# Shared units moved behind the routed loop of a mixture-of-experts kernel, and the low part of the shared weights moved to VectorE

## The diff under test

The low part of the shared weights (`w_shared[:, LO]`, two halves) is made by VectorE, not by GpSimd, and ScalarE makes both high halves earlier. Units 9 to 15 all stand behind the last routed item. The combination of blocks 0 to 2 (ScalarE's weighing, VectorE's adds) moves from behind the loop to behind units 12, 13 and 14 in those engines' programs. Around the first pair, TensorE turns its slots after unit 7's down projection and not ahead of it, VectorE makes `xt_lo` of it ahead of adding the shared block, and `weigh_choices` moves from behind both stagings to ahead of the first.

```diff
--- before.py
+++ after.py
@@ -52,6 +52,7 @@
     SINGLES = (E - 1) // 2 * 2
     PAIR_TILES = (SLOT_TILES - SINGLES) // 2
     ROUTED = PAIR_TILES + SINGLES
+    LAST_UNIT = BLOCKS * CHUNKS - 1
     SLOTS = SLOT_TILES * P
     LAST_START = float((SLOT_TILES - 1) * P)
     GROUP = N // W
@@ -62,15 +63,10 @@
 
 
     FRONT = 9
-    SHARED_AFTER = {3: 1, 7: 1, 11: 1}
     ITEMS = [("S", u) for u in range(FRONT)]
     for r in range(ROUTED):
         ITEMS.append(("P" if r < PAIR_TILES else "T", r))
-        for _ in range(SHARED_AFTER.get(r, 0)):
-            ITEMS.append(("S", sum(k == "S" for k, _ in ITEMS)))
-    while sum(k == "S" for k, _ in ITEMS) < BLOCKS * CHUNKS:
-        ITEMS.append(("S", sum(k == "S" for k, _ in ITEMS)))
-    assert sum(k == "S" for k, _ in ITEMS) == BLOCKS * CHUNKS
+    ITEMS.extend(("S", u) for u in range(FRONT, BLOCKS * CHUNKS))
 
     FIRST = [sum(2 if k == "P" else 1 for k, _ in ITEMS[:i]) for i in range(len(ITEMS) + 1)]
     ITEM_OF = {item: i for i, item in enumerate(ITEMS)}
@@ -278,6 +274,8 @@
         COUNT_AFTER, CODES_AFTER = 2, 6
         TURN_AFTER = {("S", 1): 1, ("S", 7): 2, ("P", PAIR_TILES // 2): 3}
 
+        COMBINE_AFTER = {LAST_UNIT - 3: 0, LAST_UNIT - 2: 1, LAST_UNIT - 1: 2}
+
         BY_VECTOR = [3, 5]
 
         def block_tiles(b):
@@ -417,12 +415,6 @@
             nc.gpsimd.iota(tile_start[:, :, :], [[P, SLOT_TILES], [0, GROUPS]], base=0, channel_multiplier=0,
                            **loose).then_inc(const_ready, 1)
 
-            for half in range(2):
-                pool.wait_ge(w_hi_ready, half + 1)
-                nc.gpsimd.tensor_tensor(shared_half(w_shared[:, LO, :], half), shared_half(raw[:, SHARED, :], half),
-                                        shared_half(w_shared[:, HI, :].bitcast(F32), half),
-                                        ALU.subtract).then_inc(w_lo_ready, 1)
-
             def gather(m):
                 if m >= SLOT_RING:
                     pool.wait_ge(xt_turned, item_of_tile(m - SLOT_RING) + 1)
@@ -660,9 +652,6 @@
                     count_picks()
                 if kind == "S" and n == CODES_AFTER:
                     sum_codes()
-                if (kind, n) == ("S", FRONT - 1):
-                    turn_slots(0)
-                    pe.wait_ge(experts_ready, 1)
                 if kind != "S" and n + 1 < ROUTED:
                     turn_slots(n + 1)
                 if kind != "S":
@@ -673,6 +662,9 @@
                     down(i - 2)
                 if i >= 1 and ITEMS[i - 1][0] != "T":
                     down(i - 1)
+                if (kind, n) == ("S", FRONT - 1):
+                    turn_slots(0)
+                    pe.wait_ge(experts_ready, 1)
             down(len(ITEMS) - 1)
 
         @block.scalar
@@ -700,13 +692,13 @@
                     .then_inc(mod_hi_ready, 1)
 
             take_rows(0)
-            take_rows(1)
             act.wait_ge(shared_in, 16)
             round_shared(0)
+            take_rows(1)
+            round_shared(1)
             take_rows(2)
             round_rows(0)
             take_rows(4)
-            round_shared(1)
             act.wait_ge(shifted_ready, 2)
             nc.scalar.activation(soft[:, :, :], soft[:, :, :], ACT.Exp).then_inc(exp_ready, 1)
             nc.scalar.preload_act_table(ACT.Silu)
@@ -742,6 +734,14 @@
                 at = m % Y_RING
                 nc.scalar.activation(y_row[:, at:at + 2, :], p_y[:, 0:2 * H].rearrange("p (n h) -> p n h", h=H),
                                      ACT.Copy).then_inc(y_taken, 1)
+
+            def weigh_firsts(b):
+                if b == 0:
+                    act.wait_ge(weights_ready, 1)
+                act.wait_ge(pairs_in[b][0], 16)
+                for t in range(b * BLOCK_TILES, (b + 1) * BLOCK_TILES):
+                    nc.scalar.activation(pair_in[0][:, t, :], pair_in[0][:, t, :], ACT.Copy,
+                                         scale=weight[:, 0, t:t + 1]).then_inc(first_weighed, 1)
 
             def copy_hidden(r):
                 k = r - PAIR_TILES
@@ -777,13 +777,9 @@
                     copy_hidden(ITEMS[i - 1][1])
                 if i >= 1 and ITEMS[i - 1][0] == "P":
                     take_y_pair(ITEMS[i - 1][1])
-
-            act.wait_ge(weights_ready, 1)
-            for b in range(BLOCKS):
-                act.wait_ge(pairs_in[b][0], 16)
-                for t in range(b * BLOCK_TILES, (b + 1) * BLOCK_TILES):
-                    nc.scalar.activation(pair_in[0][:, t, :], pair_in[0][:, t, :], ACT.Copy,
-                                         scale=weight[:, 0, t:t + 1]).then_inc(first_weighed, 1)
+                if kind == "S" and n in COMBINE_AFTER:
+                    weigh_firsts(COMBINE_AFTER[n])
+            weigh_firsts(BLOCKS - 1)
 
         @block.vector
         def _(dve):
@@ -834,9 +830,17 @@
                 nc.vector.tensor_tensor(mod_lo[:, cols], p_turned[b][:, :], mod_hi[:, cols].bitcast(F32),
                                         ALU.subtract).then_inc(mod_lo_ready, 1)
 
+            def low_shared(half):
+                dve.wait_ge(w_hi_ready, half + 1)
+                nc.vector.tensor_tensor(shared_half(w_shared[:, LO, :], half), shared_half(raw[:, SHARED, :], half),
+                                        shared_half(w_shared[:, HI, :].bitcast(F32), half),
+                                        ALU.subtract).then_inc(w_lo_ready, 1)
+
+            low_shared(0)
             take_rows(3)
             low_rows(0)
             take_rows(5)
+            low_shared(1)
 
             HALVES = [slice(at, at + TILES // 2) for at in (0, TILES // 2)]
 
@@ -1046,6 +1050,11 @@
                 return nc.vector.tensor_tensor(acc[:, block_tiles(b), :], acc[:, block_tiles(b), :],
                                                pair_in[0][:, block_tiles(b), :], ALU.add)
 
+            def combine(b):
+                added = add_seconds(b)
+                after(marked(added[-1]))
+                add_firsts(b).then_inc(combined, 1)
+
             second_choice(first_choice())
             experts = []
             for i, (kind, n) in enumerate(ITEMS):
@@ -1054,6 +1063,8 @@
                     gated(h)
                 if kind == "P":
                     gated(h + 1)
+                if (kind, n) == ("S", FRONT - 1):
+                    slots_low(0)
                 if i >= 1 and ITEMS[i - 1][0] == "S" and ITEMS[i - 1][1] % CHUNKS == CHUNKS - 1:
                     shared_add(ITEMS[i - 1][1] // CHUNKS)
                 if (kind, n) == ("S", 2):
@@ -1070,13 +1081,12 @@
                 if (kind, n) in TURN_AFTER:
                     low_rows(TURN_AFTER[kind, n])
                 if (kind, n) == ("S", FRONT - 2):
+                    weigh_choices()
                     dve.wait_ge(experts_ready, 1)
                     experts.extend(experts_of(0, 2))
                     stage_low(0, experts[0])
                 if (kind, n) == ("S", FRONT - 1):
-                    slots_low(0)
                     stage_low(1, experts[1])
-                    weigh_choices()
                 if kind != "S":
                     if n + 1 < ROUTED:
                         slots_low(n + 1)
@@ -1085,10 +1095,8 @@
                         stage_low(n + 2, experts[n + 2])
                 if i >= 2 and ITEMS[i - 2][0] == "T":
                     take_y_single(ITEMS[i - 2][1])
-            for b in range(BLOCKS - 1):
-                added = add_seconds(b)
-                after(marked(added[-1]))
-                add_firsts(b).then_inc(combined, 1)
+                if kind == "S" and n in COMBINE_AFTER:
+                    combine(COMBINE_AFTER[n])
             for half in range(2):
                 dve.wait_ge(s_y_summed, BLOCKS + half)
                 at = half * HALF * H
```

## What the kernel has to compute

```python
# x: (8, 256, 128), cond: (8, 128); H = 128, DFF = 512, 7 routed experts, top 2
ys = cond * H ** -0.5
d = rsqrt(einsum('bi,io->bo', ys * ys, w * w) + 1e-8)
flat = (einsum('bsi,io->bso', x * ys[:, None, :], w) * d[:, None, :]).reshape(-1, H)

def swiglu(flat, gate_w, up_w, down_w):
    return silu(flat @ gate_w.T) * (flat @ up_w.T) @ down_w.T

out = swiglu(flat, shared_gate, shared_up, shared_down)
probs = softmax(flat @ router_w.T)
top_vals, top_idx = top_k(probs, 2)
top_vals = top_vals / (top_vals.sum(-1, keepdims=True) + 1e-9)
combine = sum(one_hot(top_idx, 7) * top_vals[..., None], axis=1)
for e in range(7):
    routed += combine[:, e:e+1] * swiglu(flat, routed_gate[e], routed_up[e], routed_down[e])
return x + (out + routed).reshape(x.shape)
```

## Baseline

| what | us |
|---|---|
| median of 3 runs | 174.63 (174.16 to 176.18) |
| profiled execution, its own time | 175.57 |
| its span | 172.7 |
| PE busy | 150.3 (87%) |
| DVE busy | 110.8 (64%) |
| ACT busy | 89.1 (52%) |
| POOL busy | 85.8 (50%) |
| first matmul of the shared expert (unit 0) starts | 13.02 |
| first matmul of the first pair item starts | 43.05 |
| first matmul of unit 12 starts | 148.79 |
| last scatter is issued by GpSimd | 154.66 |
| first read of `pair_rows` is issued | 157.13 |

### Its profile

The page is one execution under the profiler, slowest core; times in us unless marked ns, Lnnn a source line. Parts: engine busy times, 40 slices in busy tenths (PEclk is TensorE's granted clock), DMA queues, the critical chain, the costliest instruction groups (busy, mean ns, idle before and its releaser), DMA issues.

```text
span 172.7 us, 3420 instructions
## 1 busy us (share of the span) xinstructions
PE 150.3 (87%) x1153; PEld 140.0 (81%) x1153; DVE 110.8 (64%) x288; ACT 89.1 (52%) x152; POOL 85.8 (50%) x109
## 2 busy tenths in 40 slices
PE   7878899885989999999998999979999899989300
PEld 6876788873999999999998999969999788878300
DVE  5638789967975762766637655466657686332594
ACT  7475322054545663666736666355567776422460
POOL 7923000047714777757777377775577723430000
PEclk9999999999999999999999999999999999999965
DMA  4999999001110112111111111122021200003983
GB/s 110 295 391 335 386 328 363 19 14 47 46 32 21 46 53 59 46 37 52 51 46 60 35 46 46 49 62 47 15 66 42 54 26 24 26 30 117 258 249 122
DMA packets 14336, 17.91 MB, mean 104 GB/s; under 512 B 1712, under 2 KB 10032, under 8 KB 14320
## 3 DMA queue, kind: packets, MB, share of 16 engines
q1 hardware_dynamic: 11888, 12.72, 22.9%
q0 software_dynamic: 2432, 4.99, 10.1%
HBM read 13.11 MB, written 4.59 MB: 103 GB/s over the span
## 4 chain that ended last, share of the span: by engine, by line
PE 73%; DVE 7%; DMA 4%; issue 4%; ACT 2%; SPq 1%; POOL 1%; DVEq 0%; POOLq 0%
PE p_y L615 17%; PE p_gate L511 7%; PE p_s L598 6%; PE p_gate L512 6%; PE p_gate L513 6%; PE p_up L513 6%; PE p_up L511 6%; PE p_up L512 6%; DMA pair_in<-pair_rows 3%; PE p_y L624 3%; PE p_x L567 2%; DVE acc L1039 2%; PE p_x L506 2%; PE p_h L578 2%; DMA pair_rows<-y_row,dst_row 1%
## 5 line engine op out<-in xcount | busy, mean ns | idle before, releaser
L1001 DVE TENSOR_TENSOR hidden<-silu,p_up 128x512 f32<-128x512 f32 x54 | 36.9, 686 | 31.5 <-PE p_up L513 25.9
L729 ACT ACTIVATE silu<-p_gate 128x512 f32<-128x512 f32 x54 | 32.2, 599 | 47.5 <-PE p_gate L513 45.1
L435 POOL DMA_INDIRECT pair_rows<-y_row,dst_row x38 | 38.4, 1011 | 31.8 <-ACT y_row L743 12.6
L429 POOL DMA_INDIRECT slot_in<-mod_rows,src_row x38 | 37.4, 984 | 33.7 <-DVE dst_row L993 22.4
L1015 DVE TENSOR_TENSOR staged<-raw,staged 128x256 fp32r<-128x256 f32 x88 | 31.6, 420 | 14.3 <-ACT staged L722 14.3
L615 PE MATMUL p_y<-wt_down,hidden 128*128 x256 | 31.2, 275 | 0.0
L615 PEld LDWEIGHTS p_y<-wt_down,hidden 128*128 128x128 f32 x256 | 30.1, 192 | 0.3
L722 ACT ACTIVATE staged<-raw 128x1024 fp32r x22 | 23.2, 1057 | 2.0 <-issue 0.8
L511 PE MATMUL p_gate<-xt_hi,staged 128*128 128x256 f32 x64 | 19.3, 302 | 3.8 <-issue 3.7
L513 PE MATMUL p_up<-xt_lo,staged 128*128 128x256 f32 x64 | 18.1, 283 | 0.0
L511 PE MATMUL p_up<-xt_hi,staged 128*128 128x256 f32 x64 | 18.1, 283 | 0.0
(11 more groups left out here) (193 smaller groups left out, 246.6 us busy)
## 6 DMA issues: line engine op xcount, KB each, us to landing
raw<-weights SPq DMA_DIRECT2D x8, 512.0 KB, 8.0
pair_in<-pair_rows SPq DMA_DIRECT2D x8, 256.0 KB, 5.3
wt_down<-weights SPq DMA_DIRECT2D x1, 1792.0 KB, 15.4
x_sb<-x_t SPq DMA_DIRECT2D x4, 256.0 KB, 6.4
mod_rows<-rows SPq DMA_DIRECT2D x2, 512.0 KB, 10.3
out<-acc SPq DMA_DIRECT2D x3, 256.0 KB, 2.8
slot_in<-mod_rows,src_row POOLq DMA_INDIRECT x38, 2.5
pair_rows<-y_row,dst_row POOLq DMA_INDIRECT x38, 2.3
```

What stands on the lines that cost most here:

```text
L429: nc.gpsimd.indirect_dma_start(slot_in[:, m % SLOT_RING, :], None, mod_rows[:, :], bass.IndirectOffsetOnAxis(src_row[:, m:m + 1], 0)).then ...
L435: nc.gpsimd.indirect_dma_start(pair_rows[:, :], bass.IndirectOffsetOnAxis(dst_row[:, m:m + 1], 0), y_row[:, m % Y_RING, :], None).then_inc ...
L729: nc.scalar.activation(silu[:, h % 2, :], p_gate[h % 2][:, :], ACT.Silu).then_inc(silu_ready, 1)
L1001: nc.vector.tensor_tensor(hidden[:, h % HIDDEN_RING, :], silu[:, h % 2, :], p_up[h % 2][:, :], ALU.mult)\
```

## Timing with the edit

Faster: a run takes 4.1% less time than it did.

The changed kernel took 168.38 us (median of 5 runs, 167.17 to 172.08) against 175.58 us before, measured beside it (174.16 to 177.07). The ratio is 0.9587, 95% interval 0.9498 to 0.9676: 4.1% faster, 7.2 us by the medians. The forecast was 167.0 us, range 164.8 to 169.8.

The account below looks back on a forecast made before the run. TensorE bounds the kernel to the last routed item, then the scattered-row reads and VectorE's combination set the end. Reads 10.3 us sooner (3.4 plus 6.9), span 7.7 less at 165.0, giving 167.0 us, range 164.8 to 169.8.

Parts of the forecast that it names:

- 10.3 sooner at the reads: Reads of scattered rows: TensorE's work ends 3.4 us sooner, three units leaving the loop give 6.9; 157.1 to 146.8.
- 2.6 given back: Tail: reads come 10.3 us sooner but the span falls only 7.7, to 165.0; combinations stand before the last multiplies.
- The lead of the gathers: Loop: GpSimd needs about 5.15 us a pair against TensorE's 4.88, but its lead of eight tiles covers that.
- The stalls of the loop: Loop: of 3.7 us of stalls under "issue", about 1.8 stand at lone shared units too short for turning, and go.
- The first silu: Front: faster VectorE compares save 1.1 us, VectorE's own second low half costs an estimated 0.7 of it; net 0.4.
- The first pair: After the front: its projection starts once the early low part is made, about 0.6 us sooner.
- the second: Second pair: without the weighing of choices behind the first pair's projection, it starts about 0.6 us sooner.
- The tail: After the reads: three combinations of 1.9 us, multiplies of 0.7; last multiply 159.0, down projection 160.0, final adds 162.7.
- The slower way of the prediction: Tail and loop: landing waits serialize the last three units with their combinations, GpSimd stalls the loop; 177 us, slower 0.02.

Follow-up runs that it names:

- the front's part: Kernel before with only the low part on VectorE and the first pair's new order; shared units stay in loop, combination last: 175.49 us, ratio 0.9994.
- the second trace: The changed kernel run once more with no edit, for a second profile: 169.98 us, ratio 0.9669 to the kernel before.

## Looking back

### Why the prediction held, and where its steps missed

**The main cause.** The kernel became 7.2 us faster (ratio 0.9587, interval 0.9498 to 0.9676) mainly because three shared units and the stalls around them left the stretch ahead of the last scatter. From the second pair item to the first single item the kernel before took 82.96 us and the changed one 75.34. With only the tail's part of the change (units and combinations moved, old front) that stretch took 75.24 us and the kernel 171.32 against 176.06 us; with only the front's part it took 82.94 us, and the kernel's time could not be told from before (175.49 us, interval of the ratio 0.9935 to 1.0054).

**The sum.** Leaving out stretches of the front at a granted clock of 0.50, the changed kernel gained 0.67 us to the first silu, 0.53 about the first two pairs (6.06 + 4.88 before, 6.08 + 4.33 after) and 7.62 in the loop, 8.8 together, and gave 2.5 back between the reads of the scattered rows and the last add (13.26 before, 15.77 after): 6.3 us net. The two measurements gave 7.2 and 6.1 us. The prediction had 10.3 sooner at the reads, 2.6 given back, 7.7 net. It held because its misses ahead of the reads partly cancelled and came to 1.5 us, and because its give-back lies within what the five traces with this order of the tail show, 1.6 to 3.6 us. That the second trace gave 2.5 is in part luck: 1.6 and 1.7 are the two traces whose last down projection ran at a granted clock of 1.00.

**The lead of the gathers (missed, the largest).** The prediction held that GpSimd, at 5.15 us for a pair against TensorE's 4.88, would be covered by its lead of eight tiles. It was not. Transfers start 1.29 us apart, four a pair, so each pair uses up 0.27 us of the lead; the kernel before gave GpSimd a rest at each lone shared unit, and the change took the rests away. The time between the issue of a pair's second gather and its use fell from 5.56 us at the fifth pair to 3.04 at the fourteenth, against 2.5 that a gather mostly takes to land, and the two gathers of the sixteenth pair took 3.6 and 3.7, as they did before the change, where 8.4 us were left for the second. So TensorE waited for gathered rows, and the starts of the last four pairs lay 5.01, 5.58 and 5.88 us apart. With the lead and its ring set to twelve tiles they lay 4.88, 4.87 and 4.89 apart, the stretch fell from 75.34 to 73.49 us and the kernel took 167.61 us against 177.25 (ratio 0.9378 to 0.9509). So 1.85 us went to a lead that was too short for GpSimd's pace and the slow gathers together; the longer lead hides both, and their shares stay open. The rate was rightly read; the slack it ran against was not counted out pair by pair.

**The stalls of the loop (undersized).** The prediction let 1.8 us go with the three units. The loop without these stalls and without waits for gathered rows took 73.49 us (with twelve tiles of lead), 9.47 less than before; three units at 2.29 are 6.87, so 2.6 us of stalls had stood around them, 0.8 more than forecast. That offset part of the miss above.

**The first silu (undersized).** Forecast 0.4, measured 0.67 in every trace with the new front. The two compares on VectorE had taken 1.42 us while GpSimd made the second low half, and take 0.34 now. The kernel with the tail's part alone, and so with the old front, showed the slow compares again:

```profile
14.93 1.29 POOL L420 TENSOR_TENSOR w_shared<-raw,w_shared 128x512 fp32r<-128x512 f32 x1 [1.24 <-ACT w_shared L692]
15.00 1.43 DVE L864 TENSOR_TENSOR tie<-rows,best 128x56 f32<-128x56 f32 x2
```

The saving was sized rightly: the time from the first compare to the subtraction whose result ScalarE waits for was 1.34 us before and is 0.26 now. The cost was not: VectorE's own second low half takes 0.68 us, but it starts as soon as the last copy of `rows` is done, where VectorE had a short gap before. From that copy to the first reduction behind it the time grew from 0.38 us to 0.80, so the low half cost the chain 0.42 us and not 0.7. Before, then in the changed kernel's second trace:

```profile
12.48 0.29 DVE L829 COPY rows<-p_gate 128x135 f32<-128x135 f32 x1
12.86 0.33 DVE L855 TENSOR_REDUCE best<-rows 128x8 f32<-128x56 f32 x2
...
14.11 0.29 DVE L825 COPY rows<-p_gate 128x135 f32<-128x135 f32 x1
14.31 0.68 DVE L835 TENSOR_TENSOR w_shared<-raw,w_shared 128x512 fp32r<-128x512 f32 x1
14.91 0.32 DVE L859 TENSOR_REDUCE best<-rows 128x8 f32<-128x56 f32 x2
```

The compares took 1.43 us beside GpSimd's subtraction of 1.29 us, and 0.34 without it; what holds them there no trace shows.

**The first pair (missed), the second (right).** The first pair was to start 0.6 us sooner and did not (6.08 us after the third `mod_lo`, 6.06 before). The steps that weigh the choices went in ahead of the first staging (the split of an expert's weights), and behind them came a gap of 0.77 us in the trace, where VectorE's program loads the experts' numbers into registers; before, that load stood where VectorE waited 0.95 us for ScalarE's staging in any case, and the prediction left the gap out. The changed kernel's row, at the end of that gap:

```profile
41.42 1.43 DVE L1019 TENSOR_TENSOR staged<-raw,staged 128x256 fp32r<-128x256 f32 x4 [0.75 <-issue]
```

The weighing and the gap together took what the missing add of the shared block gave. With the weighing put late again the first pair did start 0.84 us sooner than before the change (5.22 us after the third `mod_lo`), but the second then came 5.45 us after it instead of 4.33. The second pair's gain of 0.55 us was forecast at 0.6.

**The tail (right in its order, its sizes inside a wide spread).** The combinations of blocks 0 to 2 do stand ahead of the last multiplies. Forecast from the reads' issue to the end of the last multiply, the last down projection and the last add: 12.2, 13.2 and 15.9 us; measured 11.6, 13.3 and 15.8 in the changed kernel's second trace, and 11.2 to 12.3, 12.4 to 14.4 and 14.8 to 16.8 over the five traces with this order. The late ends hold a last down projection that fell to a granted clock of 0.50, and the second block's rows landed at different times (its adds began 6.4 to 7.5 us after the issue). With the combinations behind the last unit the down projection ended sooner, after 10.4 us, but the last add later, after 17.2 us, and the kernel took 171.62 us beside 169.98, with intervals that overlap. So VectorE's work sets the end there, and it gains by starting while TensorE still has units to do, although it then keeps TensorE waiting.

**The other side.** The slower way of the prediction, 177 us, asked for the last units and their combinations in turn and for GpSimd stalling the loop. GpSimd's stall did come, at 1.85 us. The last three units did take turns with the combinations, but what the tail gave back, 1.6 to 3.6 us, was about what the forecast itself had set for it.

What stays open: why the two gathers of the sixteenth pair land late in every trace; whether the changed kernel meets the slow stretches of TensorE's clock more often than the one before. The one trace of before has none outside its tail, and six of the seven of the changed kernel and its variants have one between 30 and 48 us.

### What to carry to other kernels

Filler work inside a loop may hide that another engine is slower for each iteration than the one that is full: before it is taken out, subtract the two rates (here 5.15 and 4.88 us for a pair), multiply by the iterations and compare with the lead of the ring, less the slowest landing of a transfer (here 3.7 us, up to 4.0 with the tail's part alone, not the median of 2.5). Work that only has to be done by the end belongs behind the last producer of a long chain of transfers; then look at what stands in program order on the engine that takes the transfers in, as its part of the work becomes the end (here 7.62 us gained in the loop, 2.5 given back behind the reads). Work moved "into idle time" on an engine should be priced with the waits that it uncovers, here 0.75 us where registers are loaded, and not with its own time alone.

### What the runs showed of the hardware

The small matmuls of the front ran at two paces with the same code: 275 ns in the trace of before and in that with the combinations last, 421 ns in the remaining six, and the first shared matmul came at 14.35 to 15.75 us in those six and at 12.70 or 13.02 in the two. That the slower pace is a granted clock of 0.50 is the author's estimate, from what follows. No trace has a record of the clock there: the records begin at 8.9 to 11.8 us in the six and at 4.6 us in the two, and ahead of them the profile prints 1.00 in all eight. But the pace changes where the record begins, at 11.8 us in the kernel with only the front's part (ns: least, median, most):

```profile
L473 PE MATMUL p_up<-w_mod,x_sb x12: 279/432/434, 9.4 to 11.8; 128*128 128x135 f32 x12
L473 PE MATMUL p_s<-w_mod,x_sb x6: 276/278/278, 11.9 to 12.5; 128*128 128x135 f32 x6
```

And 421 ns is what a 128x128 matmul took at a recorded granted clock of 0.50, 275 at 1.00, as in the last two down projections of the changed kernel's second trace:

```profile
L590 PE MATMUL p_h<-wt_down,hidden x4: 275/275/275, 161.1 to 161.4; 128*128 128x128 f32 x4
161.11:161.72 0.61, 0.61 (x6) 0.42 (x4) 0.58 (x3) 0.61 (x3) 0.00 (x0) 1.00 1.02 317
...
L590 PE MATMUL p_h<-wt_down,hidden x4: 421/421/421, 163.6 to 164.2; 128*128 128x128 f32 x4
163.60:164.65 1.05, 1.05 (x5) 0.75 (x4) 0.42 (x1) 0.00 (x0) 0.00 (x0) 0.50 0.48 153
```

(The rows of numbers are the window, its length, busy time of PE, PEld, DVE, ACT and POOL, granted clock, DMA share, GB/s.) So the front most likely ran at 0.50 until its record begins. How long it did so varied for the same front: the first shared matmul came at 12.70 us with the combinations last and at 14.65 in the changed kernel's second trace. What sets it no run shows.

Six of the seven traces other than that of before lose 0.7 to 1.6 us (stretches between the same events compared, as the 5.71 us between the first two pairs against 4.33) in a stretch at a granted clock of 0.50 between 30 and 48 us, at different places of the program. TensorE did not always stand idle ahead of it: before the fall shown here, at 33.7 us, it had worked without a gap since 31.73, after an idle time of 0.45 us, while in the changed kernel's first trace it was busy for 0.02 us between 42 and 44 and the clock fell at 43.8. Shown for the changed kernel's second execution, in the columns above:

```profile
34.00:36.00 2.00, 2.00 (x15) 2.00 (x13) 1.83 (x9) 0.00 (x0) 0.00 (x0) 0.50 0.00 0
36.00:38.00 2.00, 2.00 (x9) 1.57 (x9) 0.72 (x5) 0.54 (x1) 0.31 (x1) 0.73 0.00 0
```

What brought it on was not found.

In the tail the clock fell in three of the five traces with the combinations between the units while the last down projection was waiting or running. In the changed kernel's second trace the last unit's down projection, after idle times of 0.33 and 1.22 us, ran at a mean granted clock of 0.63 and took 1.71 us (162.94 to 164.65, the first row below, in the columns above); in the kernel with only the tail's part, after the same wait of 1.22 us, the clock stayed at 1.00 and it took 1.15 (the other two). So the waits alone don't decide it.

```profile
162.94:164.65 1.71, 1.71 (x8) 1.41 (x8) 0.42 (x1) 0.00 (x0) 0.00 (x0) 0.63 0.48 153
...
163.46 0.71 PE L596 MATMUL p_y<-wt_down,hidden 128*128 128x128 f32 x4 [1.22 <-DVE hidden L1009]
164.00 0.61 PE L596 MATMUL p_h<-wt_down,hidden 128*128 128x128 f32 x4
```
